# Causal attention block: mask by spare contraction rows, plain reductions for the row maxima, four operand slots, and side operations moved behind their producers

### What is the reference?

```python
def attn(x, ln_w, ln_b, wq, wk, wv, wo):
    y = layernorm(x, ln_w, ln_b)
    q, k, v = (einsum('bsd,hde->bhse', y, w) for w in (wq, wk, wv))
    scores = einsum('bhse,bhte->bhst', q, k) / sqrt(8) + causal     # -inf above the diagonal
    a = einsum('bhst,bhte->bshe', softmax(scores), v)
    return a.reshape(32, 256, 128) @ wo + x

def ffn(x):
    return x @ W.T + b + x @ (up_aux @ (lora_up @ (lora_down @ down_aux))).T

x = layernorm(x + attn(x))
x = layernorm(x + ffn(x))
```

### What does the change do?

The causal mask of the diagonal blocks is put into the contraction: rows 74 to 127 of the operand slots, unused so far, hold constants (made once by GpSimd and copied into each slot at its first use) whose products add a large negative number above the diagonal; the query weights are scaled by 2^-72 for that and the exponential scales back. The maxima scores of a batch lie in 12 units of 512 columns (four heads' first blocks, or two heads' second rows of blocks) and one plain `tensor_reduce` reads each. The operand ring has four slots instead of three. The scores come in the order of `head`, eight slots later, from three banks. Two groups of four heads add into one PV accumulator, so that PV copies, transposes and divisions go by eight heads. The maxima of all 16 heads are split, transposed and loaded at once. The second normalization moves from ScalarE to VectorE, the last from ScalarE to GpSimd, the additions of epsilon from VectorE to GpSimd; the bias is added on VectorE and the identity is put into the FFN's weight. `xa` has four buffers, and stores and loads of the queue are ordered anew. The large fills of the setup are left out or made at first use.

```diff
+HALVES = HEADS // HALF
 VW = P // GROUP
+SUB = VW // 2
+VBLOCK = VW + SUB
...
-LOWEST = -3.0e38
-RING = 3
+RING = 4
...
+Q_SCALE = 2.0 ** -72
+RUN = 3
+Q_MASK = [2.0 ** 70, 2.0 ** -5, 2.0 ** -80]
+K_MASK = [0.0, -(2.0 ** -94), -(2.0 ** -19)]
+K_AFTER = -(2.0 ** 56)
+LAG = 8
+UNITS = 12
+UNIT_AT = {u * 4 // 3: u for u in range(UNITS)}
+SCORE_BANKS = 3
+SCORE_BANK = [0, 1, 2] * 4 + [0, 1, 2, 1]
...
+def head(slot):
+    return slot // HALF * HALF + 2 * (slot % GROUP) + slot % HALF // GROUP
...
+            def rstd(it, mean_var, mv, ve, rs, added, signal, offset):
+                pool.wait_ge(mean_var, it.done(offset))
                 alone(pool, "pool")
...
+                pool.tensor_scalar(ve[:, :], mv[:, :, 1:2].rearrange("p n o -> p (n o)"), EPS, None, ALU.add)\
+                    .then_inc(added, 1)
+                pool.wait_ge(added, it.done(offset))
+                pool.tensor_tensor(rs[:, :], ve[:, :], power[:, :], ALU.pow).then_inc(signal, 1)
+            def normalize(to, source, mv, rs, signal):
+                for n in range(NB):
+                    ins = pool.tensor_scalar(to[:, n, :], source[:, n, :], mv[:, n, 0:1], rs[:, n:n + 1],
+                                             ALU.subtract, ALU.mult)
+                ins.then_inc(signal, 1)
...
+            def split_maxima(it, offset):
+                pool.wait_ge(s_mread[UNITS - 1], it.done(offset))
+                pool.wait_ge(s_mTp, it.done(offset - 1))
+                alone(pool, "pool")
+                pool.tensor_copy(mpart[:, :, 0, :], rowmax[:, :, :]).then_inc(s_mp1, 1)
+                pool.wait_ge(s_mp1, it.done(offset))
+                pool.tensor_tensor(mpart[:, :, 1, :], rowmax[:, :, :], mpart[:, :, 0, :], ALU.subtract).then_inc(s_mp2, 1)
...
             def step(it):
                 if it.runs(0):
...
+                    split_maxima(it, 0)
                 if it.runs(-1):
...
+                    mask(it, 1, -1)
+                if it.runs(3):
+                    rstd(it, s_mv1, mv1, ve1, rs1, s_ve1, s_rs1, 3)
+                if it.runs(3):
+                    pool.wait_ge(s_rs1, it.done(3))
+                    pool.wait_ge(s_xT, it.done(2))
+                    alone(pool, "pool")
+                    normalize(xhat, xa[it.ring(3)], mv1, rs1, s_xhat)
+                if it.runs(-1):
+                    mask(it, 2, -1)
+                if first_use(it, 3):
+                    fill_v(it.base + 3)
+                if it.runs(-3):
+                    rstd(it, s_mv3, mv3, ve3, rs3, s_ve3, s_rs3, -3)
+                if it.runs(-3):
+                    pool.wait_ge(s_rs3, it.done(-3))
+                    pool.wait_ge(s_st, it.done(-4, 16))
+                    alone(pool, "pool")
+                    normalize(y, f, mv3, rs3, s_y)
+                if it.runs(-1):
+                    mask(it, 3, -1)
                 if it.runs(-2):
...
+                    rstd(it, s_mv2, mv2, ve2, rs2, s_ve2, s_rs2, -2)
                 if it.runs(0):
                     mask(it, 0, 0)
...
+                if it.runs(3):
+                    pool.wait_ge(s_p2, it.done(3))
                     pool.tensor_tensor(parts[:, 2, :, :], rest[:, :, :], parts[:, 1, :, :],
                                        ALU.subtract).then_inc(s_p3, 1)
...
+            make_masks()
...
+            def row_max(it, unit):
+                quad, kind = unit // 3, unit % 3
+                if unit == 0:
+                    dve.wait_ge(s_mp2, it.done(0))
+                    alone(dve, "dve")
+                dve.wait_ge(s_mscore[unit], it.done(1))
+                b = max_bank[unit % 2]
+                if kind == 0:
+                    to, of = rowmax[:, 0, quad * GROUP:quad * GROUP + GROUP], b[:, :].rearrange("p (h s) -> p h s", s=P)
+                else:
+                    h = quad * GROUP + 2 * (kind - 1)
+                    to, of = rowmax[:, 1, h:h + 2], b[:, :].rearrange("p (h s) -> p h s", s=SEQ)
+                dve.tensor_reduce(to, of, AX.X, ALU.max).then_inc(s_mread[unit], 1)
+            def normalize_heads(it, half, offset, bank):
+                pvT = bank[:, 0:SEQ].rearrange("p (n c w) -> p n c w", n=NB, c=HALF)
+                dve.wait_ge(s_ot[half], it.done(offset))
+                dve.reciprocal(rden[half][:, :, :], pvT[:, :, :, HD]).then_inc(s_rden[half], 1)
+                if half == 0:
                     dve.wait_ge(s_aT, it.done(offset - 1))
...
+                dve.wait_ge(s_rden[half], it.done(offset))
+                alone(dve, "dve")
+                dve.tensor_tensor(attn[:, :, half * HALF * HD:(half + 1) * HALF * HD].rearrange("p n (c e) -> p n c e", c=HALF),
+                                  pvT[:, :, :, 0:HD],
+                                  rden[half][:, :, :].rearrange("p n (c o) -> p n c o", o=1).to_broadcast([P, NB, HALF, HD]),
+                                  ALU.mult).then_inc(s_norm[half], 1)
...
-                        dve.wait_ge(s_mscore[h], it.done(1))
...
-                        for n, (a, b) in enumerate(((0, P), (P, PW))):
-                            ins = dve.tensor_tensor_reduce(max_bank[h % 2][:, a:b], max_bank[h % 2][:, a:b],
-                                                           causal[:, SEQ - (b - a):SEQ], 1.0, LOWEST, ALU.add, ALU.max,
-                                                           rowmax[half][:, n, c:c + 1])
-                        ins.then_inc(s_mread[h], 1)
...
+                for s in range(HEADS):
+                    if s in UNIT_AT and it.runs(1):
+                        row_max(it, UNIT_AT[s])
+                    side(it, s)
...
+            def max_scores(it, unit):
                 q, k = qx[it.ring(1)], kx[it.ring(1)]
+                quad, kind = unit // 3, unit % 3
+                if unit == 0:
+                    pe.wait_ge(s_expand, it.done(1, EXPAND))
+                pe.wait_ge(s_mread[(unit - 2) % UNITS], it.done(1 if unit >= 2 else 0))
+                b = max_bank[unit % 2]
+                if kind == 0:
+                    for g in range(GROUP):
+                        h = quad * GROUP + g
+                        ins = pe.matmul(b[:, g * P:g * P + P], q[:, h, 0:P], k[:, h, 0:P], start=True, stop=True)
+                else:
+                    for g in range(2):
+                        h = quad * GROUP + 2 * (kind - 1) + g
+                        pe.matmul(b[:, g * SEQ:g * SEQ + P], q[:, h, P:SEQ], k[:, h, P:SEQ], start=True, stop=True)
+                        ins = pe.matmul(b[:, g * SEQ + P:g * SEQ + SEQ], q[0:SCORE_ROWS, h, P:SEQ],
+                                        k[0:SCORE_ROWS, h, 0:P], start=True, stop=True)
+                ins.then_inc(s_mscore[unit], 1)
+            def scores(it, h, offset):
+                q, k, i = qx[it.ring(offset)], kx[it.ring(offset)], head(h)
                 if h == 0:
...
-                bank = max_bank[h % 2]
-                pe.matmul(bank[:, 0:P], q[:, h, 0:P], k[:, h, 0:P], start=True, stop=True)
-                pe.matmul(bank[:, P:PW], q[:, h, P:SEQ], k[:, h, 0:SEQ],
-                          start=True, stop=True).then_inc(s_mscore[h], 1)
...
-                pe.matmul(bank[:, 0:SEQ], k[:, h, 0:P], q[:, h, :], start=True, stop=True)
-                pe.matmul(bank[:, SEQ:PW], k[:, h, P:SEQ], q[:, h, P:SEQ],
+                    pe.wait_ge(s_mrow, it.done(offset, MAX_ROWS))
+                last = last_in_bank(h)
+                pe.wait_ge(s_exp[last % HEADS], it.done(offset if last >= 0 else offset - 1))
+                b = score_bank[SCORE_BANK[h]]
+                pe.matmul(b[:, 0:SEQ], k[0:SCORE_ROWS, i, 0:P], q[0:SCORE_ROWS, i, :], start=True, stop=True)
+                pe.matmul(b[:, SEQ:PW], k[0:SCORE_ROWS, i, P:SEQ], q[0:SCORE_ROWS, i, P:SEQ],
                           start=True, stop=True).then_inc(s_score[h], 1)
...
+                if s == 3 and it.runs(0):
+                    pe.wait_ge(s_x1Ts, it.done(-3))
+                    max_transpose(it, 0)
+                if s == 4 and it.runs(-2):
+                    pe.wait_ge(s_f, it.done(-3))
+                    pe.wait_ge(s_norm[1], it.done(-2))
+                    transpose2(bank7, lambda n: attn[:, n, :], s_aT)
+                if s == 4 and it.runs(-1):
+                    pv(it, 1, -1)
+                if s == 5 and it.runs(-2):
+                    pe.wait_ge(s_aTs, it.done(-2))
+                    pe.wait_ge(s_aTs, it.done(-2))
+                    linear(bank7, attnT, wo_s, s_wo)
+                if s == 6 and it.runs(3):
+                    pe.wait_ge(s_mT, it.done(0))
+                    pe.wait_ge(s_xhat, it.done(3))
+                    transpose2(bank6, lambda n: xhat[:, n, :], s_xT)
+                if s == 8 and it.runs(-1):
+                    pe.wait_ge(s_z, it.done(-2))
+                    pe.wait_ge(s_pvs[0], it.done(-1))
+                    transpose2(bank7, lambda n: pv_s[0][:, n * P:n * P + P], s_ot[0])
+                if s == 10 and it.runs(3):
```

(195 more changed lines are left out.)

469 lines of the change are left out of this document (141 added, 328 removed).

### What does the profiler show before the change?

The page is one execution under the profiler, slowest core; times in us unless marked ns, Lnnn a source line. Parts: engine busy times, 40 slices in busy tenths (PEclk is TensorE's granted clock), DMA queues, the critical chain, the costliest instruction groups (busy, mean ns, idle before and its releaser), DMA issues.

```text
span 678.9 us, 18688 instructions
## 1 busy us (share of the span) xinstructions
PE 543.5 (80%) x5192; PEld 327.1 (48%) x5192; DVE 515.3 (76%) x2959; ACT 407.1 (60%) x1025; POOL 352.9 (52%) x494
## 2 busy tenths in 40 slices
PE   1267788798878889898888887888888888798893
PEld 0124345455545545555555554555555554455442
DVE  6166568888768878888888886789788877778764
ACT  0214446666656667776766675577576655666683
POOL 7404345646546546655655654555456554644352
PEclk9999779999889999989999997999899988989896
DMA  1343344544334554444444444545344435534210
GB/s 33 92 104 92 74 114 119 127 104 121 99 80 108 125 127 126 118 111 120 112 114 113 112 121 90 126 111 118 100 117 115 109 90 127 117 88 104 53 32 25
DMA packets 70891, 69.35 MB, mean 102 GB/s; under 512 B 6955, under 2 KB 66146, under 8 KB 66146
## 3 DMA queue, kind: packets, MB, share of 16 engines
q1 hardware_dynamic: 70818, 68.61, 41.0%
HBM read 47.07 MB, written 20.99 MB: 100 GB/s over the span
## 4 chain that ended last, share of the span: by engine, by line
DMA 31%; PE 29%; DVE 16%; issue 10%; POOL 5%; SPq 5%; ACT 3%; POOLq 0%; DVEq 0%; ACTq 0%
DMA kx<-k_rows 14%; DMA qx<-mT 13%; DVE max_bank L576 6%; PE pv_bank L637 5%; DMA q_rows<-parts 4%; PE bank L669 4%; DVE rowmax L576 4%; PE score_bank L621 4%; PE max_bank L610 3%; PE max_bank L609 3%; PE bank L670 3%; POOL parts L329 2%; SPq L236 2%; PE bank L645 2%; POOL probs L310 2%
## 5 line engine op out<-in xcount | busy, mean ns | idle before, releaser
L576 DVE CUSTOM_DVE_ANT_0 max_bank<-max_bank,causal 128x128 f32<-128x128 f32 (+1 forms) x1024 | 341.2, 377 | 109.4 <-PE max_bank L610 101.8
L437 ACT ACTIVATE probs<-score_bank 128x384 f32<-128x384 f32 x512 | 244.6, 493 | 204.0 <-PE score_bank L622 202.4
L609 PE MATMUL max_bank<-kx,qx 128*128 128x128 bf16 x512 | 118.8, 232 | 99.6 <-DMA kx<-k_rows 67.3
L310 POOL TENSOR_SCALAR_AFFINE_SELECT probs<-probs 128x1024 f32<-128x1024 f32 x128 | 140.2, 1095 | 62.2 <-ACT probs L437 60.6
L316 POOL TENSOR_TENSOR rs<-ve,power 128x2 f32<-128x2 f32 x96 | 67.5, 703 | 154.9 <-DVE ve L478 151.6
L621 PE MATMUL score_bank<-qx,kx 128*128 128x256 bf16 x512 | 145.1, 284 | 3.6 <-DMA qx<-mT 2.2
L610 PE MATMUL max_bank<-kx,qx 128*128 128x256 bf16 x512 | 147.3, 288 | 0.0
L576 DVE DVE_READ_ACCUMULATOR2_ANT rowmax<- 128x1 f32 x1024 | 143.6, 140 | 0.2
L637 PE MATMUL pv_bank<-probs,v_ext 128*32 128x256 f32 (+1 forms) x2048 | 138.9, 344 | 0.8 <-POOL probs L310 0.8
L609 PEld LDWEIGHTS max_bank<-kx,qx 128*128 128x128 bf16 x512 | 51.4, 100 | 153.5 <-DVE rowmax L576 66.5
L622 PE MATMUL score_bank<-qx,kx 128*128 128x128 bf16 x512 | 115.5, 226 | 0.0
(11 more groups left out here) (69 smaller groups left out, 738.0 us busy)
## 6 DMA issues: line engine op xcount, KB each, us to landing
kx<-k_rows SPq DMA_DIRECT2D x96, 192.0 KB
qx<-q_rows SPq DMA_DIRECT2D x64, 192.0 KB
qx<-q_rows SPq DMA_DIRECT2D x32, 208.0 KB
q_rows<-parts SPq DMA_DIRECT2D x32, 192.0 KB, 2.1
k_rows<-parts SPq DMA_DIRECT2D x32, 192.0 KB, 2.4
xa<-in_x SPq DMA_DIRECT2D x32, 128.0 KB, 2.2
k_rows<-parts SPq DMA_DIRECT2D x32, 128.0 KB, 2.3
xr<-in_x SPq DMA_DIRECT2D x32, 128.0 KB, 2.3
```

The source lines that it names most:

```text
L310: pool.affine_select(out=t, in_=t, compare_op=ALU.is_ge, fill=0.0, base=0, pattern=[[0, GROUP * NB], [1, P]], channel_multiplier=-1)\
L437: act.activation(probs[:, h, 0:PW], score_bank[h % 2][:, 0:PW], ACT.Exp, scale=SCALE)\
L576: ins = dve.tensor_tensor_reduce(max_bank[h % 2][:, a:b], max_bank[h % 2][:, a:b], causal[:, SEQ - (b - a):SEQ], 1.0, LOWEST, ALU.add, ALU ...
L609: pe.matmul(bank[:, 0:P], q[:, h, 0:P], k[:, h, 0:P], start=True, stop=True)
```

### How long did it take before?

| | before |
|---|---|
| timed executions, median | 674.22 us |
| the profiled execution's own time (its span) | 678.9 us |
| PE busy | 543.5 us (80%) |
| VectorE busy | 515.3 us (76%) |
| ScalarE busy | 407.1 us (60%) |
| GpSimd busy | 352.9 us (52%) |
| chain that ended last | DMA 31%, PE 29%, DVE 16%, issue 10% |

### What happened to the run time?

New time over old: 0.790, so faster.

The changed kernel takes 532.23 us (median of 4 executions, 531.52 to 537.8) against 674.42 us of the kernel before on the same chip: a ratio of 0.790, 95% interval 0.784 to 0.796. It is faster by 142 us, near the forecast of 540 us. Executions of one kernel fall into a faster and a slower state; medians here are of all executions, ratios of those in the faster state.

The account below looks back on a forecast made before the run. The maxima banks were taken to bind VectorE and TensorE at 18.4 us a batch, falling to TensorE's 14.5: 125 us over 32 batches, plus about 10 from setup, partly lost to drain; 674.2 - 134 = 540 us, 8 in 10 between 498 and 592.

Parts of the forecast that it names:

- The step that failed: Row maxima: two banks, released only when VectorE has read them, bind VectorE and TensorE, each about 15.8 us a batch.
- The step that was passed over in a clause: Queue loads and cross-engine chains: a fourth operand slot and lagged side operations should hide them; no size given.
- the sum: Whole kernel: 32 x (18.4 - 14.5) is 125 us, with the ends 134 us off 674.2, giving 540 us.
- TensorE was put at 14.5 us: TensorE per batch: 16 more maxima matmuls, half of the PV transposes, fewer waits; estimated at 14.5 us, the new period.
- VectorE was put at about 12 us: VectorE per batch: 12 plain reductions replace 32 masked ones with their accumulator reads, so busy time falls to about 12 us.
- GpSimd at 12.4: GpSimd per batch: gains output normalization and small additions, loses the bias addition; about 12.4 us.
- ScalarE at 10: ScalarE per batch: loses two normalizations and half of the PV copies; about 10 us.
- The price of a 512-column reduction: VectorE's plain reductions: priced by a 686 ns subtraction from PSUM, so 12 cost at most about 8.2 us a batch.
- The period before: Steady stretch of the kernel before: 87 exponentials, or 5.4 batches, in 100 us, so 18.4 us a batch.
- the shorter setup: Start of the kernel: large fills move to first use, giving about 10 us more.
- the longer drain: End of the kernel: the lagged scores partly take back the setup's gain of about 10 us; no own size given.
- The other side: GpSimd's in-order waits delay the split of all maxima: period 19 us, 690 us in all; slower was given 0.03.

### Why the time came out as forecast, and the mechanism did not

**What made the kernel faster.** Two closed loops through the DMA queue were opened; each is a chain of steps that starts one batch's work only when the last batch's has come round, so that the period cannot be shorter than one round. In the first, the next operands were multiplied, split into parts, stored to DRAM and loaded back within one iteration, behind the very matmul that waited for them: 7.1 us of work, 2.1 us of store, 9.1 us of load until the next round, 18.3 us in the trace with the reductions replaced alone. Preparing the operands one batch earlier, with the fourth slot and the second buffers that this needs and nothing else changed, took the kernel from 673.5 to 623.9 us. The changed kernel does the same: its products, parts and store are made for the batch three ahead instead of two, and TensorE's waits for operand loads fell from 67.3 us to 4.6 us over the run. In the second, the row maxima went behind those loads in the queue (4.05 us for 4 KB in the trace with plain reductions and early operands, 4.5 to 4.9 us in the kernel before), and the scores at the head of TensorE's order waited for them. With the plain reductions and the earlier operands 611.2 us were measured, and with three quarters of the operand loads left out as well 572.5 us. In the changed kernel the maxima of all heads are issued ahead of the operands (1.8 us to land) and the scores come eight slots later; with a lag of four slots it took 670.9 us instead of 532.2. So about 50 of the 142 us are shown for the first loop and 13 for the plain reductions behind it; the 39 us of the lighter loads are the second loop's or the lighter traffic's, and 40 us are left.

**The step that failed** is the first: that the two maxima banks bind VectorE and TensorE together, so that 12 plain reductions in place of 32 masked ones free the period. With that part alone VectorE's busy time fell from 86.0 to 69.0 of 100 us, and the kernel took 678.4 us against 673.5 (ratio 1.0065, interval 1.0006 to 1.0125): nothing gained. TensorE's wait for the operand loads rose instead, from 67.3 to 100.5 us over the run. A wait of TensorE for VectorE inside an iteration was real but had slack, because the iteration as a whole waited for its operands. The slack was small: with the operands early and VectorE's work unchanged, a batch still took 17.1 us, where the kernel before took 18.9. Once the operands came early, the reductions were worth something: 623.9 to 611.2 us.

**The step that was passed over in a clause** is the main one: that a fourth slot and the lag "should let the queue's loads and the cross-engine chains hide". It got no term in the sum, though the profile before showed DMA as the largest part (31%) of the chain that ended last. That the loads and chains did hide was assumed and not worked out: with half the lag all of the gain was lost. The fourth operand slot itself is worth 20 us beside the lag: with the load released one batch later the changed kernel took 552.3 us, and TensorE waited 31.8 us for loads instead of 4.6.

**Why the sum was right all the same.** It took the busy times of the engines as the floor once waits are gone, and nearly all are gone. That 540 us came so near is partly luck. TensorE was put at 14.5 us of busy time a batch, without a row to price it, and that was taken as the new period; it is busy 13.4 us, and 0.9 us of gaps that the sum did not have bring the period to 14.3. VectorE was put at about 12 us (12.0), GpSimd at 12.4 (11.8), ScalarE at 10 (10.4). The price of a 512-column reduction, borrowed from a subtraction of 512 columns at 686 ns, was right: 683 ns.

**What was mis-sized.** The period before was read as 18.4 us from one stretch; from the first exponential to the last it was 603.4 us for 511 steps of a sixteenth of a batch, or 18.9 us a batch. After, 458.7 us make 14.4 us. So the steady part gave 145 us instead of 125. At the ends the shorter setup gave 7.6 us, where about 10 was forecast, and the longer drain took 4.5 us back (from the last exponential to the end 24.0 us instead of 19.5). Together that is the 148 us between the two profiled executions (678.9 and 531.1 us), where the sum had 134.

**The other side**, a period of 19 us by GpSimd's order delaying the split of the maxima, did not come: from 300 to 400 us GpSimd is busy 82.6 us and ends no wait of VectorE.

**What stays open.** The run with three quarters of the operand loads left out does not separate the rows' place in the queue from the lighter load of the transfer engines; a kernel with the rows issued ahead of full loads and nothing else changed was not tried. From its 572.5 us to 532.2 us no single part was isolated. From the first exponential to the last it took 15.5 us a batch (its first and last batches load all heads), the changed kernel 14.4, which over 32 batches is some 37 us. TensorE's busy time fell from 14.9 to 13.4 us a batch between 300 and 400 us; which of the PV accumulation by eight heads, the fewer transposes and the moved normalizations gave that was not tried. TensorE's clock is a smaller part: from the first exponential to the last it was granted 0.95 before and 0.98 after, so that the lower clock cost at most some 0.05 of 603 us and 0.02 of 459 us, about 20 us of the gain (an estimate).

### What carries over to other kernels?

Where a software pipeline stores to DRAM and loads back, add up one round from load to load in the trace, with the engines' order of work in it; if the sum is the period, as here, taking work outside the round off an engine gives nothing until the round spans more iterations, however busy that engine is. Then look at what small transfer stands behind a large one in the same queue, and issue it first. Once the loops are open, the busy time of the fullest engine is a near forecast of the period: 13.4 of 14.3 us here.

### What did the runs show of the hardware?

A wait of 2.6 us cost TensorE more than its length: behind five such waits the next 3.8 us ran at a granted clock of 0.50 to 0.61, mostly at the lower of its two levels of 1.2 GHz (half speed) and 2.4 GHz, and matmuls of 256 columns there took up to 0.42 us instead of 0.27. It did not happen every time: with the plain reductions alone, six waits of 2.3 to 3.0 us were followed by 0.60 to 0.63 three times and by 1.00 three times. A load of 4 KB took 4.05 us from its issue's end behind 1.2 MB of operand loads and 0.5 MB of stores on the same queue, and one of 8 KB ahead of them 1.8 us. A plain reduction of 512 columns from PSUM took 683 ns, while the masked ones took 463 ns for 256 columns and 287 ns for 128, each with a read of the accumulator of 139 ns.
